# A graph network layer stack: float32r parts, spread edge weights and an earlier dense start

## What was changed

Layer 3 splits its dense inputs and folded weights in float32r parts as layer 2 does, and makes three products of each one. In both layers the top part is now copied by ScalarE, the rest stays on VectorE, and both come one turn later than the split did in layer 2 (the products of layer 3 two turns later than before). The first eight dense tiles are worked at every second turn, from the first turn on, and no longer all after the eighth. In layer 3 the weights of a chunk are no longer read by a broadcast DMA: VectorE copies four columns of them, and TensorE spreads them into a bank of PSUM by four transposes, from which VectorE multiplies. Some tensors of the setup lie elsewhere in memory.

```diff
 def pipeline(eng, rounds, streams, total=None):
+                    if late and isinstance(i, int) and i * slots + j - lag < late:
+                        tile, odd = divmod(i * slots + j - lag + late, 2)
+                        if odd or tile < 0:
+                            continue
+                        at, slot = divmod(tile, slots)
...
 def dense_layer(ph, n, kb, mb, h_in, h_out, ps):
-            split = n == 2
-            ahead = late + split
+            split = n >= 2
+            ahead = late + 2 * split
...
                     if split:
-                        wait_use(pe, spl[j], i, 2 * kb * CH)
+                        wait_use(pe, spl[j], i, kb * CH)
...
-                            w_top, w_rest = wparts
+                            w_top, w_rest = wparts if n == 2 else wparts3
...
+            def scalar_split(act):
+                def tops(i, j):
+                    wait_use(act, got[j], i, 16)
+                    i2, j2 = before(i, j, 2, NS)
+                    wait_use(act, mm[j2], i2, per)
+                    for u, k, cc in halves():
+                        act.activation(top[:, j % 2, k, cc], hi[:, j, k, cc], ACT.Copy).then_inc(tp[j], 1)
+                return NS, [(late + 1, tops)], None
...
+                def rests(i, j):
                     i2, j2 = before(i, j, 2, NS)
                     wait_use(dve, mm[j2], i2, per)
-                        dve.tensor_copy(top_u, x_u).then_inc(spl[j], 1)
-                        wait_use(dve, spl[j], i, 2 * kb * CH, 2 * u + 1)
-                        dve.tensor_tensor(rest[:, j % 2, k, cc], x_u, top_u.bitcast(FP), ALU.subtract).then_inc(spl[j], 1)
+                    for u, k, cc in halves():
+                        wait_use(dve, tp[j], i, kb * CH, u + 1)
+                        dve.tensor_tensor(rest[:, j % 2, k, cc], hi[:, j, k, cc], top[:, j % 2, k, cc].bitcast(FP), ALU.subtract).then_inc(spl[j], 1)
+                return NS, [(late + 1, rests)], None
...
 def edge_layer(ph, n, ps, slots):
-                    sp.dma_start(cf[:, j, :], line(r_ew, k)).then_inc(in_b[j], 16)
+                    if n == 2:
+                        sp.dma_start(cf[:, j, :], line(r_ew, k)).then_inc(in_b[j], 16)
...
+                def spread(i, j):
+                    i1, j1 = before(i, j, 1, slots)
+                    wait_use(pe, msg[j1], i1, kb)
+                    wait_use(pe, cwc[j], i)
+                    for g in range(EG):
+                        ins = pe.transpose(ps[:, BW, g * P:(g + 1) * P], cw[:, j, g:g + 1].broadcast_to([P, C]), ident[:, :])
+                    ins.then_inc(spr[j], 1)
...
                 stages += [(l_dst, dst)]
+                stages += [(l_src, spread)] if n == 3 else []
...
                 def sums(i, j):
-                    wait_use(dve, in_b[j], i, 32)
+                    wait_use(dve, in_b[j], i, 16 * (4 - n))
+                    if n == 3:
+                        wait_use(dve, spr[j], i)
                     for k in range(kb):
                         wait_use(dve, aff[j], i, kb, k + 1)
-                        dve.tensor_tensor(xa[:, j, k, :], xa[:, j, k, :], cf[:, j, :], ALU.mult).then_inc(msg[j], 1)
+                        weight = cf[:, j, :] if n == 2 else ps[:, BW, 0:CW]
+                        dve.tensor_tensor(xa[:, j, k, :], xa[:, j, k, :], weight, ALU.mult).then_inc(msg[j], 1)
...
+                def weights(i, j):
+                    wait_use(dve, spr[j], i - 1)
+                    dve.sem_inc(gate_w, 1)
+                    dve.tensor_copy(cw[:, j, :], ew_c[:, bass.ds((i * slots + j) * EG, EG)]).then_inc(cwc[j], 1)
+
                 stages = [(l_dst, statistics)]
+                stages += [(0, weights)] if n == 3 else []
                 stages += [(l_turn, source_z)] if n == 2 else []
                 stages += [(l_sum, sums)]
...
         with Phase(nc, "l3") as ph:
-            side_by_side(ph, DI, [edge_layer(ph, 3, ps, ES), dense_layer(ph, 3, 2, 1, h2, h3, ps)],
+            splitting, dense = dense_layer(ph, 3, 2, 1, h2, h3, ps)
+            side_by_side(ph, DI, [splitting, edge_layer(ph, 3, ps, ES), dense],
                          last=fold(ph, 3, 1, BN, None, None, None, None))
```

More of the change, by code:

```diff
@@ L113, in pipeline @@
         return
-    most = max(slots for slots, _ in streams)
-    extra = max(-(-lag // slots) for slots, stages in streams for lag, _ in stages)
+    most = max(slots for slots, _, _ in streams)
+    extra = max(-(-lag // slots) for slots, stages, _ in streams for lag, _ in stages)
+    ahead = max(-(-(lag + late) // slots) if late else 0 for slots, stages, late in streams for lag, _ in stages)
     def round_(i):
         for turn in range(most):
-            for slots, stages in streams:
+            for slots, stages, late in streams:
                 if (turn + 1) * slots % most:
@@ L124, in round_ @@
                     at, slot = before(i, j, lag, slots)
+                    if late and isinstance(i, int) and i * slots + j - lag < late:
[3 more added lines that the diff above has]
+                        at, slot = divmod(tile, slots)
                     if not isinstance(at, int) or at >= 0 and at * slots + slot < (total or units(slots)):
                         step(at, slot)
-    peeled = min(extra + 1, rounds)
+    peeled = min(max(extra + 1, ahead), rounds)
     for i in range(peeled):
@@ L148, in run @@
     def run(eng, name):
-        parts = [w[name](eng) for w in works if name in w]
+        parts = [(w, w[name](eng)) for w in works if name in w]
         if parts:
-            pipeline(eng, rounds, [(slots, stages) for slots, stages, _ in parts], total)
-            for _, _, end in parts:
+            pipeline(eng, rounds, [(slots, stages, w.get("late", 0)) for w, (slots, stages, _) in parts], total)
+            for _, (_, _, end) in parts:
                 if end:
@@ L238, in build @@
         ones_row = sb("ones_row", [1, 128], BF)
-        zero_row = sb("zero_row", [P, 2 * TC])
         w1 = sb("w1", [C, 1, H1])
@@ L244, in build @@
         wparts = [sb(f"wroot2_{n}", [C, 2, H1], FR) for n in ("top", "rest")]
+        wparts3 = [sb(f"wroot3_{n}", [C, 2, C], FR) for n in ("top", "rest")]
         bias = [None] + [sb(f"bias{n}", [C, k]) for n, k in ((1, 2), (2, 2), (3, 1))]
@@ L255, in build @@
         inv_c = sb("inv_deg_src_cols", [P, ET])
+        ew_c = sb("weight_cols", [P, ET])
         rounds_first = sb("rounds_first", [1, 2, EI], I32)
         rounds_norm = sb("rounds_norm", [1, 3, EI], I32)
-        ones = sb("ones", [P, 128])
         zeros_c = sb("zeros_c", [128, 1])
@@ L261, in build @@
         quiet = [None, sb("quiet1", [C, 2]), sb("quiet2", [C, 2]), sb("quiet3", [C, 1])]
-        moments = sb("moments0", [C, TC])
         front = keep.enter_context(ExitStack())
@@ L269, in build @@
         wroot[2], wfold[1] = front_sb("wroot2", [C, 2, H1]), front_sb("w1_fold", [C, 1, H1])
+        moments = front_sb("moments0", [C, TC])
         mval = front_sb("map_values", [P, ET, 2])
         src_c = front_sb("src_cols", [P, ET], I32)
-        ew_c = front_sb("weight_cols", [P, ET])
         gathered = {key: [keep.enter_context(nc.semaphore(f"sw_{key}{j}")) for j in range(n)]
@@ L298, in build @@
             above, count = ph.sb("above", [1, EI, DI - 1]), ph.sb("rounds", [1, 5, EI])
+            ones, zero_row = ph.sb("ones", [P, 128]), ph.sb("zero_row", [P, 2 * TC])
             pst, pst2, pst3, pst4 = ph.pb("ps", 1), ph.pb("ps2", 1), ph.pb("ps3", 1), ph.pb("ps4", 5)
@@ L964, in dense_layer @@
             st, sto, gate = ph.slots("dn_stat", NS), ph.slots("dn_stored", NS), ph.sem("dn_gate")
-            spl = ph.slots("dn_split", NS)
-            split = n == 2
-            ahead = late + split
+            spl, tp = ph.slots("dn_rest", NS), ph.slots("dn_top", NS)
+            split = n >= 2
+            ahead = late + 2 * split
             hi = ph.sb("dn_hi", [C, NS, kb, W])
@@ L1040, in vector, with halves @@
                 return NS, [(ahead + 1, statistics)], end
+            def halves():
+                for u in range(kb * CH):
+                    k, c = divmod(u, CH)
+                    yield u, k, slice(c * CW, (c + 1) * CW)
+            def scalar_split(act):
[6 more added lines that the diff above has]
+                return NS, [(late + 1, tops)], None
             def vector_split(dve):
-                def parts(i, j):
-                    wait_use(dve, got[j], i, 16)
+                def rests(i, j):
                     i2, j2 = before(i, j, 2, NS)
                     wait_use(dve, mm[j2], i2, per)
[L1049 to L1052, removed]
-                        dve.tensor_copy(top_u, x_u).then_inc(spl[j], 1)
-                        wait_use(dve, spl[j], i, 2 * kb * CH, 2 * u + 1)
-                        dve.tensor_tensor(rest[:, j % 2, k, cc], x_u, top_u.bitcast(FP), ALU.subtract).then_inc(spl[j], 1)
-                return NS, [(late, parts)], None
```

(20 more changed lines are left out.)

## The program it belongs to

```python
def _graph_conv(x, src, dst, ew, Wrel, brel, Wroot, n):
    agg = jax.ops.segment_sum(ew[:, None] * x[src], dst, num_segments=n)
    return agg @ Wrel + brel + x @ Wroot
...
xn = _bn(x, g0, be0)
h = _bn(jax.nn.relu(_gcn_conv(xn, src, dst, edge_weight, W1, b1, n)), g1, be1)
h = _bn(jax.nn.relu(_graph_conv(h, src, dst, edge_weight, Wrel2, brel2, Wroot2, n)), g2, be2)
h = _bn(jax.nn.relu(_graph_conv(h, src, dst, edge_weight, Wrel3, brel3, Wroot3, n)), g3, be3)
...
h = jnp.maximum(_layernorm(x, axis=-1), 0.0)
x = x + _L0_gnn_ref(h, edge_index, edge_weight, ...)
return x
```

## Where the time went without the edit

| | |
|---|---|
| time, median of 3 runs | 3646.67 us (3641.67 to 3651.36) |
| profiled execution | 3623.68 us, span 3621.8 us |
| TensorE, VectorE, ScalarE busy | 83%, 67%, 51% of the span |
| layer 2, 1600 to 2300 us: TensorE, VectorE, ScalarE busy | 700.00, 618.46, 367.98 us |
| layer 3, 2480 to 2560 us: TensorE, VectorE, ScalarE busy | 80.00, 38.43, 32.78 us |
| DMA share and rate in 2480 to 2560 us | 1.00, 353 GB/s |
| first and last dense product of layer 3 | 2380.1 and 3105.0 us |

### Its profile

The page is one execution under the profiler, slowest core; times in us unless marked ns, Lnnn a source line. Parts: engine busy times, 40 slices in busy tenths (PEclk is TensorE's granted clock), DMA queues, the critical chain, the costliest instruction groups (busy, mean ns, idle before and its releaser), DMA issues. The chain is left out here.

```text
span 3621.8 us, 49573 instructions
## 1 busy us (share of the span) xinstructions
PE 3003.1 (83%) x11465; PEld 1793.7 (50%) x11465; DVE 2411.1 (67%) x5287; ACT 1846.6 (51%) x3090; POOL 1394.7 (39%) x1390
## 2 busy tenths in 40 slices
PE   3666599998997599999999999599999999555553
PEld 3665354554443366666666666344444444343442
DVE  6987487888778488888888889634444444433332
ACT  4999366666665255555555555234444444233332
POOL 1657555555552433333333332032222221044353
PEclk9999799999999799999999999799999999655555
DMA  5998598998987699999999999599999999799996
GB/s 195 348 344 285 159 322 303 326 326 298 326 317 265 202 376 357 368 360 365 359 357 360 360 358 361 172 314 348 367 357 350 350 362 351 277 415 416 415 416 273
DMA packets 387815, 1193.40 MB, mean 330 GB/s; under 512 B 61096, under 2 KB 133913, under 8 KB 337571
## 3 DMA queue, kind: packets, MB, share of 16 engines
q1 hardware_dynamic: 336912, 1101.10, 80.2%
q0 software_dynamic: 47040, 90.56, 11.1%
q10 hardware_dynamic: 3794, 1.03, 0.1%
HBM read 664.34 MB, written 528.12 MB: 329 GB/s over the span
## 5 line engine op out<-in xcount | busy, mean ns | idle before, releaser
L1168 POOL DMA_INDIRECT l_ed_gathered<-agg_rows,pos_cols x392 | 408.1, 1041 | 744.6 <-PE l_ps L1203 448.3
L1023 ACT ACTIVATE l_dn_ho<-l_ps,bias_fold 128x512 f32<-128x512 f32 x588 | 403.6, 686 | 425.0 <-PE l_ps L1011 425.0
L1034 DVE BATCH_NORM_STATS2 bn_stats_all<-l_dn_ho 128x512 f32 (+1 forms) x588 | 370.4, 677 | 81.6 <-ACT l_dn_ho L1023 81.6
L1175 POOL DMA_INDIRECT l_ed_x_rows<-in_x,dst_cols x196 | 192.0, 979 | 581.6 <-DMA x_dst<-l_ed_x_rows 536.1
L673 PE MATMUL l_ps<-l_dn_columns,w_fold 128*128 128x512 f32 x784 | 384.8, 615 | 26.3 <-ACT l_dn_ho L708 26.2
L1548 PE MATMUL out_ps<-ident,out_od_hi 128*128 128x128 f32 x784 | 192.0, 426 | 194.7 <-ACT out_od_hi L1536 194.7
L1011 PE MATMUL l_ps<-l_dn_hi,wroot_fold 128*128 128x512 f32 x784 | 344.7, 593 | 0.7 <-DMA l_dn_hi<-h_dense 0.7
L1527 POOL DMA_INDIRECT out<-out_rows_dst,out_cols x196 | 187.6, 957 | 376.1 <-DMA out<-out_od_ot 315.2
L1011 PE MATMUL l_ps<-l_dn_top,wroot_top 128*128 128x512 f32 x784 | 329.6, 420 | 0.0
L1300 DVE BATCH_NORM_STATS2 bn_stats_all<-l_ed_ho 128x512 f32 (+1 forms) x147 | 96.8, 685 | 343.3 <-ACT l_ed_ho L1352 343.3
L786 POOL DMA_INDIRECT l_ed_src_rows<-h_rows,src_cols x196 | 205.3, 1048 | 280.0 <-PE l_ps L868 214.4
(11 more groups left out here) (214 smaller groups left out, 5663.1 us busy)
## 6 DMA issues: line engine op xcount, KB each, us to landing
h_dense<-l_dn_ho SPq DMA_DIRECT2D x196, 1024.0 KB, 8.7
l_dn_hi<-h_dense SPq DMA_DIRECT2D x196, 1024.0 KB, 10.3
l_dn_rows<-h_rows SPq DMA_DIRECT2D x98, 520.0 KB, 6.5
h_rows<-norm_ln_ho SPq DMA_DIRECT2D x97, 520.0 KB, 4.3
h_dst<-l_ed_ho SPq DMA_DIRECT2D x98, 512.0 KB, 4.4
l_ed_hd<-h_dst SPq DMA_DIRECT2D x98, 512.0 KB
h_dense<-l_dn_ho SPq DMA_DIRECT2D x98, 512.0 KB, 10.5
out_od_hi<-h_dense SPq DMA_DIRECT2D x98, 512.0 KB, 14.5
```

The costliest lines, as they stand in the source:

```text
L1023: act.activation(ho[:, j, m, c * CW:(c + 1) * CW], ps[:, u % 2, 0:CW], ACT.Relu, bias=bf[:, m:m + 1]).then_inc(rl[j], 1)
L1034: dve.bn_stats(stats[:, m, (i * NS + j) * CH + c, :], ho[:, j, m, c * CW:(c + 1) * CW]).then_inc(st[j], 1)
L1168: pool.indirect_dma_start(tg[:, j, g, :], None, tab[n - 1][:, :], bass.IndirectOffsetOnAxis(ap=pos_c[:, t:t + 1], axis=0)).then_inc(gat[j] ...
```

## A guess before measuring

Layer 3's steady part was taken as bound by TensorE. From 3647 us, plus 115 in layer 3 and less 22 for early dense tiles, came 3740, about 3738 us, with a range of 3685 to 3790.

## Timing with the edit

Change in run time: +5.0%.

The changed kernel takes 3821.84 us (median of 10 runs, 3814.71 to 3830.14) against 3644.3 us for the kernel before (10 runs, 3626.26 to 3651.36). The ratio is 1.0498, with a 95% interval of 1.0478 to 1.0518: slower by 177.5 us.

The account below looks back on a forecast made before the run.

Parts of the forecast that it names:

- the sum for layer 3: Layer 3, steady part: the spread's wait less the work saved on TensorE nets +2.35 us a chunk, 115 us in all.
- one wait in layer 3: Layer 3: TensorE's spread waits for VectorE's previous multiplication, behind the destination statistics; some 3.2 us a chunk, nothing independent between.
- The gain of the float32r products: Layer 3, TensorE: each product saves about 0.17 us, eight products 1.3 us a chunk; work alone gains 0.85 us, 42 in all.
- Layer 2 gains nothing else, TensorE bounds it: Layer 2: apart from the early tiles no gain, as TensorE bounds it and its products stay.
- The early dense tiles: Start of layers 2 and 3: four tiles earlier fill idle TensorE time, saving 10 to 12 us each, 22 in all.
- The forecast's way to the other side: Layer 3: previous multiplication ends before the spread, no wait, 3583 us; chance of faster by over 0.3% is 0.11.

## Review

### Why the prediction was right in direction and wrong in size

The prediction was 3738 us, in a range of 3685 to 3790; the kernel took 3821.8 us. The direction and the main cause were right, the size was not: 93 us were forecast over the 3644.3 us of before (or 91 over the 3646.67 us known then), and 177.5 us measured. Two steps failed most: the sum for layer 3 had no term for TensorE's clock, which cost some 37 us, and layer 2 was taken to lose nothing, where it lost 41 us by the work moved to ScalarE. Together they are 78 of the 84 us by which the forecast was too low.

**The main cause of the slowdown is one wait in layer 3.** The spread of a chunk's weights overwrites the one PSUM bank from which VectorE multiplies the last chunk. In the fixed order of the turn that multiplication stands behind the statistics of the destination product that TensorE has only just made. With the spread in two banks in turn, and all work kept, the kernel took 3646.0 us in place of 3821.8, and layer 3 took 773.6 us in place of 952.2. The forecast had read this wait from the timeline of before, as 3.2 us a chunk with nothing to hide it; its own rows give 3.11 us (2705.16 to 2708.27). The trace shows 83.1 us of idle time in 27 waits, 3.1 us each, and 5.01 us from the last product group to the spread where two banks need 1.72. That is 3.29 us, or 155 us in the 47 chunks whose spread stands behind a destination product. So this step held, in its mechanism and its size. The Trainium skill, "PSUM — Partial Sum Buffer", section "Summary: rules for kernel authors", has a read of PSUM during a matmul use a different bank. The run with two banks fits that: the spread of the next chunk is written at 2823.78, ahead of the multiplication of this one at 2825.66, which reads the other bank.

**The clock was left out.** Behind the wait TensorE falls from 2.4 to 1.2 GHz in nearly every second chunk. The timeline and the windows of one such chunk (the clock is the third number from the end):

```profile
2872.84 0.65 PE L1286 MATMUL l_ps<-ident,l_ed_weight_cols 128*128 128x128 f32 x4 [2.99 <-DVE l_ed_xa L1317]
2873.33 0.72 PE L1224 MATMUL l_ps<-ident,l_ed_gathered 128*128 128x128 f32 x4
2873.84 3.50 PE L1229 MATMUL l_ps<-l_ed_hs,wroot_fold 128*128 128x512 f32 x4
```

```profile
2872.00:2874.00 2.00, 1.16 (x9) 1.16 (x10) 2.00 (x4) 0.00 (x0) 0.00 (x0) 0.92 0.99 414
2874.00:2876.00 2.00, 2.00 (x4) 0.86 (x3) 2.00 (x3) 0.00 (x0) 0.00 (x0) 0.50 1.02 415
```

Four records take 3.50 us there, and 1.88 us where the clock stays. Two chunks in a row, each from the start of one chunk's destination statistics to the next:

```profile
2815.70:2835.20 19.50, 16.43 (x53) 9.36 (x53) 11.59 (x19) 10.03 (x17) 3.78 (x4) 0.91 0.78 261
2835.20:2853.05 17.85, 14.74 (x53) 8.62 (x53) 11.58 (x18) 10.03 (x17) 3.78 (x4) 1.00 0.87 285
```

Of the 48 such stretches of layer 3, 22 have a mean clock of 0.90 or 0.91 and the others 1.00, and in the steady part the first take 19.5 and the others 17.8 us. 1.7 us in 22 chunks are some 37 us. The wait and its clock so come to 192 us. Two banks gave back 178.6 us between whole layers; most of the difference is that this kernel has some chunks of 14.8 to 16.3 us among its usual 14.5 and 14.65, and that its first destination statistics come 3.9 us later in the layer. The Trainium skill, "TensorE: Matmul & The Clock Gate", section "HAM oscillation — how this bites in real kernels", describes such a fall to half rate after a wait, paid again in each round; the trace agrees in part, as not every chunk pays here.

**The gain of the float32r products was sized too high.** The forecast took 1.3 us a chunk off for the products and added 0.44 for the spread, 0.85 us net. The stretch from the last source product of a chunk to the small product of the mask, with both dense tiles in it, in the kernel before:

```profile
2707.76 1.88 PE L1208 MATMUL l_ps<-l_ed_hs,wroot_fold 128*128 128x512 f32 x4
...
2716.44 0.39 PE L1235 MATMUL l_ps<-l_ed_mask,ones_row 1*128 1x512 bf16 x1
```

And with two banks:

```profile
2826.81 1.88 PE L1229 MATMUL l_ps<-l_ed_hs,wroot_fold 128*128 128x512 f32 x4
...
2831.08 0.39 PE L1019 MATMUL l_ps<-l_dn_top,wroot_rest 128*128 128x512 f32 x1
2831.45 0.50 PE L1019 MATMUL l_ps<-l_dn_top,wroot_top 128*128 128x512 f32 x1
2831.79 0.39 PE L1019 MATMUL l_ps<-l_dn_rest,wroot_top 128*128 128x512 f32 x1
...
2834.45 0.39 PE L1256 MATMUL l_ps<-l_ed_mask,ones_row 1*128 1x512 bf16 x1
```

That is 8.68 and 7.64 us, a gain of 1.04 us in place of 1.3. The spread adds 0.43 us (2823.78 to 2824.21). The records of a tile start 0.23 us apart, as forecast, but between the two tiles it is 0.37 and 0.34 us. The chunks of the steady part bear it out: their destination statistics start 15.1 us apart in the kernel before (2706.39, 2721.47 and 2736.64 us), and mostly 14.55 with two banks (2824.99, 2839.45 and 2854.10), 0.57 us less. The tile view of the gathered rows' transposes, whose first and last starts are 48 chunks apart, gives the mean over the whole layer, its start and end included: before (L1203), changed (L1224), and two banks (L1224).

```profile
L1203 PE MATMUL l_ps<-ident,l_ed_gathered x392: 272/273/445, 2352.8 to 3070.7; 128*128 128x128 f32 x196
```

```profile
L1224 PE MATMUL l_ps<-ident,l_ed_gathered x392: 272/273/422, 2396.5 to 3266.8; 128*128 128x128 f32 x196
```

```profile
L1224 PE MATMUL l_ps<-ident,l_ed_gathered x392: 272/273/328, 2398.7 to 3089.8; 128*128 128x128 f32 x196
```

These are 14.96, 18.13 and 14.40 us, so the net of the change was +3.17 us a chunk and not +2.35. The whole of layer 3 gained only 18.1 us without the wait (773.6 against 791.7), not 42. 0.57 us a chunk would be some 28; the rest was not taken apart. The Trainium skill, "FP8 and Floating Point Precision", section "TensorE Precision Notes", gives true float32 four passes. The trace comes near it: a float32 product takes 0.86 to 0.88 us and one float32r product 0.23, a ratio of 3.7 to 3.8.

**"Layer 2 gains nothing else, TensorE bounds it" was wrong: it lost.** The forecast counted what TensorE does and not who evicts for it. ScalarE works through its instructions in order, and with four tops, 2.18 us together, between two evictions it let TensorE stand once in a chunk: 0.63 us before the product, 1.07 us before its weight load, and 1.02 us from the start of the record before to the start of this one (1722.12 to 1723.14) where 0.23 is usual. The 0.79 us are 39 us in 49 chunks. With the tops of layer 2 on VectorE again the kernel took 3781.0 us, 40.8 us less, and layer 2 took 1144.3 us in place of 1185.9. ScalarE was only 67% busy there: its share did not show the cost, its order did.

**The early dense tiles saved about what was forecast, but in one layer.** Without them the kernel took 3840.0 us, 18.2 us more, where 22 us less a few were forecast. 19.6 us lie in layer 2, and 0.9 us in layer 3, where 10 to 12 were forecast in each. So the sum came out by luck: one layer gave nearly twice its share and the other next to nothing. Why layer 3 gained nothing was not tried.

**What the two layers come to.** Layer 2: 41.6 us for the tops, less 19.6 for the early tiles, is 22.0; 31.2 were measured. The other 9 us fit the start of the layer: without the early tiles the first dense product of layer 2 comes 85.8 us after layer 1's end, where it came after 77.0 us in the kernel before, whose split stood one turn earlier. No run changed this turn alone, so it is read from the traces and not shown. Layer 3: 155 us for the wait and 37 for the clock, less 28 for the products and the spread, is 164; 160.5 were measured. The 8.8 us ahead of layer 2 stay open.

The forecast's way to the other side, 3583 us if nothing waited, was too low for the same reasons: with two banks this wait is gone, and the kernel took 3646.0 us. Some 41 to 44 us of that are the tops of layer 2: with these on VectorE as well it took 3601.8 us.

That VectorE or ScalarE bounds layer 3 is refuted by the run with two banks, in which they were 79% and 68% busy and TensorE 99%. The split is not what slowed layer 3 either: with float32 products and the same wait the kernel took 3912.4 us.

### What to carry to other kernels

Before putting a new stage on the bounding engine, write down which instruction of which turn frees its buffer, and follow that back: if the chain comes from work the same engine has only just done, its full length is paid in every round. A second buffer, so that the wait is on the round before, took away 176 us here for one free bank. When work is moved to a less busy engine, look at what it is put in front of; an in-order engine at 67% can still hold up the one at 100%.

### What was not expected of the hardware

- A wait of 3.0 to 3.1 us a chunk lowered TensorE's mean clock to 0.92 with float32 products in layer 3 and chunks of 20.5 us, and to 0.96 with the float32r products, where nearly every second chunk paid and took 19.5 in place of 17.8 us; with the spread in two banks it was 1.00. The half-clock stretch cost 1.7 us of a chunk where it came (4.29 against 2.59 us).
- With the faster products layer 3 came to wait for DMA. With the 256 KB broadcast a chunk kept (3683.2 us) TensorE waited for the mask's transfer 33.3 of 500 us, and the kernel was 37.2 us slower than with the spread in two banks, although the spread costs TensorE 0.43 us a chunk. At the old pace the same transfers, at 354 GB/s, held nothing up; at the new one the rate was 342 GB/s. Whether the pace, the early tiles or the later lag brings the wait was not tried apart.
- With the tops on ScalarE, GpSimd was busy 403 us of the 900 in layer 2, against 300 us with them on VectorE, for 300 instructions each time. What lengthens them was not tried, and TensorE did not wait for them.
